# Sheaf pass: TensorE sums messages by source for 36 of 52 columns, GpSimd gathers all 52 and scatters 16

### What is the reference?

```python
xs, xd = (x[src], x[dst])
F_s = householder(reflection(xs, xd))
F_d = householder(reflection(xd, xs))
L_sd = -jnp.einsum('eki,ekj->eij', F_s, F_d)
...
coef = deg_inv_sqrt[src] * deg_inv_sqrt[dst]
msg_s = coef[:, None] * jnp.einsum('eij,ej->ei', L_sd, xd)
msg_d = coef[:, None] * jnp.einsum('eji,ej->ei', L_sd, xs)
out = x - jnp.zeros_like(x).at[src].add(msg_s) - jnp.zeros_like(x).at[dst].add(msg_d)
return jax.nn.relu(out)
```

### What was edited?

GpSimd gathers all 52 columns of a chunk and scatters only the last 16, one scatter after every third gather. The lookup on TensorE (`find`, `take`, the table pieces, the low and high one-hots) is gone. For the first 36 columns TensorE sums the messages by source: node number = 8 x eighth + place. VectorE multiplies each of the three bf16 pieces of a message with the one-hot of its place (8 x 16 = 128 columns, `mask`), and compares the 1568 eighths with that of each edge (`build_hot`). TensorE multiplies the first with the second, 128 x 392 in each of four banks of PSUM, which are kept through the whole pass (`add_by_source`). The sums are copied out, transposed and stored once at the end, and are a ninth table that `finish_sheaf` adds. `add_alike` serves 16 columns and is moved, with the source sums, to two turns after the chunk's network. The two new rows per edge are computed once in the setup.

```diff
@@ split_ids @@
+                for bits, shift, t in ((3, ALU.logical_shift_right, eighth), (7, ALU.bitwise_and, within)):
+                    o.link(dve.tensor_scalar(eighth_i[:, :], src[:, :], bits, None, shift))
+                    o.link(dve.tensor_copy(t[:, :], eighth_i[:, :]))
+                    dve.sem_inc(eighth_ready, 1)
...
-SPE = 36
-SJP = J - SPE
+SS = 36
+SC = J - SS
+STEPS = 18
+E8 = 8
+N8 = NP // E8
+AB = N8 // 4
...
@@ sheaf_pass, GpSimd @@
-                    for j in range(J):
-                        r = j % NSUM
-                        if not (first and j < NSUM):
-
-                            pool.wait_ge(summed[k][r], i * (16 * per_table) + 16 * (j // NSUM))
-                            pool.sem_inc(g.gate, 1)
-                        pool.indirect_dma_start(g.by_src[k][r], rows(to_row[k][:, j:j + 1]), to_add[k][:, j, 0:FD],
-                                                None, compute_op=ALU.add).then_inc(summed[k][r], 16)
-                        if gathers is not None and j % 3 == 2 and j // 3 < SJP:
-                            gather(gathers, j // 3)
...
+                    for j in range(J):
+                        if gathers is not None:
+                            gather(gathers, j)
+                        if scatters is not None and j % 3 == 1 and 4 <= j < 4 + 3 * SC:
+                            scatter(scatters, (j - 4) // 3, first)
...
@@ sheaf_pass, VectorE @@
-                    for n in range(NLO):
-                        last = dve.tensor_scalar(hot[:, n, :], low[a.k][:, q * QC * P:(q + 1) * QC * P],
-                                                 g.low_f[:, n:n + 1], None, ALU.is_equal)
...
-                    o.link(dve.tensor_tensor(picked[:, :, :, :],
-                                             found_ps[n % 2][:, :, 0:W * NHI].rearrange("p c (f h) -> p c f h", f=W),
-                                             high_hot[a.k][:, 2 * n:2 * n + 2, :].unsqueeze(2)
-                                             .to_broadcast([P, 2, W, NHI]), ALU.mult))
-                    dve.tensor_reduce(rows_t[a.k][:, SJP + 2 * n:SJP + 2 * n + 2, :], picked[:, :, :, :], AX.X,
-                                      ALU.add).then_inc(taken, 1)
...
+                def build_hot(a, n):
+
+                    S = a.c * STEPS + n
+                    if n == 0:
+                        dve.wait_ge(cuts_in[a.k], a.turn * 32 + 32)
+                    if not (early(a, 1) and n < 2):
+                        dve.wait_ge(hot_used, S - 1)
+                    for c in range(2):
+                        j = 2 * n + c
+                        last = dve.tensor_scalar(eighth_hot[n % 2][:, c, :], eighths[:, :],
+                                                 eighth_in[a.k][:, j:j + 1], None, ALU.is_equal)
+                    last.then_inc(hot_built, 1)
...
+                def mask(o, a, n):
+
+                    part, js = n // 2, slice(n % 2 * (SS // 2), (n % 2 + 1) * (SS // 2))
+                    if n == 0 and not early(a, 2):
+                        dve.wait_ge(hot_used, (a.c - 1) * STEPS)
+                    dve.wait_ge(shortened, a.c * 3 + part + 1)
+                    many = [P, SS // 2, E8, FD]
+                    last = dve.tensor_tensor(masked[a.k][:, part, js, :, :],
+                                             pieces[part][:, js, 0:FD].unsqueeze(2).to_broadcast(many),
+                                             within_hot[:, js, :].unsqueeze(3).to_broadcast(many), ALU.mult)
...
+                    for n in range(STEPS):
+                        if adds:
+                            build_hot(older(a), n)
+                        if moves and n == 0:
+                            begin(o, a)
+                        if adds and n == 3:
+                            find_places(o, older(a))
                         if reflects and 1 <= n <= 7:
                             reflect(o, old, n)
                         if reflects and n == 8:
-                            sum_by_dst(o, old, first=isinstance(old.turn, int) and old.turn == 0)
-                        if reflects and n == 14:
-                            find_places(o, old)
-                        if moves and n >= 9:
-                            compare(o, a, range((n - 9) * 6, min(J, (n - 8) * 6)))
+                            sum_by_dst(o, old)
+                        if reflects and n == 9:
+                            find_within(o, old)
+                        if reflects and 10 <= n <= 15:
+                            mask(o, old, n - 10)
+                        if moves and n >= 10:
+                            compare(o, a, range((n - 10) * 2, (n - 9) * 2))
                         if moves and n >= 6:
                             take_v(a, n - 6)
...
@@ sheaf_pass, TensorE @@
-                        for part in range(3):
-                            for k in range(NLO):
-                                last = pe.matmul(found_ps[n % 2][:, c, 0:W * NHI], hot[:, k, col * P:(col + 1) * P],
-                                                 short.column(part, k), start=part == 0 and k == 0,
-                                                 stop=part == 2 and k == NLO - 1)
...
+                def add_by_source(a, n):
+                    S = a.c * STEPS + n
+                    if n == 0:
+                        pe.wait_ge(masked_ready, a.c + 1)
+                    pe.wait_ge(hot_built, S + 1)
                     for c in range(2):
+                        for part in range(3):
+                            stationary = masked[a.k][:, part, 2 * n + c, :, :].rearrange("p l f -> p (l f)")
+                            for m in range(4):
+                                last = pe.matmul(by_src_ps[m][:, 0:AB], stationary,
+                                                 eighth_hot[n % 2][:, c, m * AB:(m + 1) * AB], start=False, stop=False)
+                    last.then_inc(hot_used, 1)
...
+                    for j in range(SC):
                         for n in range(3):
-                            last = pe.matmul(added_ps[:, j - CUTS[part], :], same[a.k][:, j, :], pieces[n][:, j, :],
+                            last = pe.matmul(added_ps[:, j, :], same[a.k][:, j, :], pieces[n][:, SS + j, :],
                                              start=n == 0, stop=n == 2)
...
+                def turn(a, moves=True, adds=True, first=False, spun=None):
+                    for n in range(STEPS):
+                        if adds:
+                            add_by_source(older(a), n)
+                        if adds and n == 1:
+                            add_alike(older(a), a.c if spun is None else spun)
                         if moves and 3 <= n <= 15:
                             spin(a, n - 3, first)
...
@@ finish_sheaf @@
-    tables = [t for ts in g.by_src for t in ts]
+    tables = [g.by_src_summed, *(t for ts in g.by_src for t in ts)]
```

More of the change, by code:

```diff
@@ L249, in _ @@
                 sp.dma_start(g.high_t.rearrange("(p j) o -> p (j o)", p=P), high[:, :]).then_inc(stored, 16)
-                sp.wait_ge(stored, 80)
+                sp.wait_ge(eighth_ready, 2)
+                sp.dma_start(g.eighth_d, eighth[:, :]).then_inc(stored, 16)
+                sp.dma_start(g.within_d, within[:, :]).then_inc(stored, 16)
+                sp.wait_ge(stored, 112)
             @block.vector
@@ L2085, in sheaf_pass @@
     MW = FD + 2
+    per_table = SC // NSUM
     with Stage(nc, name) as s:
@@ L2088, in sheaf_pass @@
         index = [s.sb(f"index{k}", [P, J], I32) for k in range(2)]
-        keep_in, src_in = ([s.sb(f"{n}{k}", [P, J]) for k in range(2)] for n in ("keep", "src"))
+        keep_in = [s.sb(f"keep{k}", [P, J]) for k in range(2)]
+        src_in = [s.sb(f"src{k}", [P, SC]) for k in range(2)]
         dst_in = [s.sb(f"dst{k}", [P, J, W]) for k in range(2)]
[L2091 to L2094, removed]
+        eighth_in, within_in = ([s.sb(f"{n}{k}", [P, SS]) for k in range(2)] for n in ("eighth", "within"))
+        all_src = s.sb("allsrc", [P, SC * P], I16)
+        same = [s.sb(f"same{k}", [P, SC, P], BF16) for k in range(2)]
         sums = [s.sb(f"sums{k}", [P, J, FD]) for k in range(2)]
[L2096 to L2099, removed]
         filled = [s.sb(f"filled{k}", [P, J, W]) for k in range(2)]
@@ L2130, in sheaf_pass, with older, early @@
         acc = by_edge(sums_d)
[L2131 to L2135, removed]
+        all_v = g.src16_d.rearrange("(c m) -> c m", m=J * P)
+        blocks = -(-N8 // P)
+        def older(a):
+            return At(a.turn - 1, a.k)
+        def early(a, c):
+            return isinstance(a.turn, int) and a.c < c
         first_marks(nc, g, name + "_m", marks, limits)
@@ L2162, in _ @@
                         turn(At(i, k))
+                sp.wait_ge(block_copied, blocks)
+                out = prod[:, :, :].rearrange("p j f -> p (j f)").rearrange("p (b w) -> p b w", w=P)
+                to = g.by_src_summed.rearrange("(h l) f -> h (l f)", l=E8)
+                whole = blocks - 1
```

(180 more changed lines are left out.)

178 lines of the change are left out of this document (73 added, 105 removed).

### What did one profiled run look like?

The page is one execution under the profiler, slowest core; times in us unless marked ns, Lnnn a source line. Parts: engine busy times, 40 slices in busy tenths (PEclk is TensorE's granted clock), DMA queues, the critical chain, the costliest instruction groups (busy, mean ns, idle before and its releaser), DMA issues. The chain is left out here.

```text
span 27030.9 us, 475054 instructions
## 1 busy us (share of the span) xinstructions
PE 22146.4 (82%) x173492; PEld 20097.6 (74%) x173492; DVE 20168.2 (75%) x43700; ACT 5925.6 (22%) x8221; POOL 16583.9 (61%) x15100
## 2 busy tenths in 40 slices
PE   0788859999949999789997588989898887388886
PEld 0677748888838888678886588888888886177775
DVE  4799968888847777667776466676766666499997
ACT  0555523333300000000000011111111111155553
POOL 1555556666645555556666388888888888455554
PEclk9999969999969999889998799999999998599998
DMA  4222211111111111111111122222222222522221
GB/s 82 69 75 75 72 43 40 44 44 43 43 30 34 33 32 35 26 37 32 32 32 26 26 40 35 40 35 35 40 35 40 35 40 25 135 67 68 68 68 47
DMA packets 1635166, 1257.52 MB, mean 47 GB/s; under 512 B 1246298, under 2 KB 1477268, under 8 KB 1591540
## 3 DMA queue, kind: packets, MB, share of 16 engines
q0 software_dynamic: 847008, 172.01, 10.4%
q1 hardware_dynamic: 676628, 626.01, 8.2%
q10 hardware_dynamic: 110016, 437.07, 4.2%
HBM read 768.36 MB, written 465.15 MB: 46 GB/s over the span
## 5 line engine op out<-in xcount | busy, mean ns | idle before, releaser
L964 PE MATMUL gat_e_found<-gat_e_parts,gat_e_lowhot 128*128 128x442 f32 (+1 forms) x27776 | 5652.4, 365 | 711.8 <-DVE gat_e_rows L928 592.2
L964 PEld LDWEIGHTS gat_e_found<-gat_e_parts,gat_e_lowhot 128*128 128x128 f32 x27776 | 5256.3, 194 | 1107.5 <-DVE gat_e_rows L928 742.1
L2428 PE MATMUL sheaf_e_found<-sheaf_e_parts,sheaf_e_lowhot 128*128 128x238 bf16 x46872 | 5291.4, 274 | 934.6 <-DVE sheaf_e_lowhot L2240 428.1
L2189 POOL DMA_INDIRECT bysrc<-sheaf_e_toadd,sheaf_e_torow x3224 | 5177.4, 1606 | 1334.8 <-issue 747.7
L2428 PEld LDWEIGHTS sheaf_e_found<-sheaf_e_parts,sheaf_e_lowhot 128*128 128x128 bf16 x46872 | 4700.5, 102 | 1371.6 <-issue 527.9
L751 POOL DMA_INDIRECT rgcn_e_rows<-rel_t,rgcn_e_index x3968 | 3753.1, 946 | 2841.6 <-DMA rgcn_e_rows<-rel_t,rgcn_e_index 1509.7
L1919 PEld LDWEIGHTS rgcn_e_found<-rgcn_e_parts,rgcn_e_lowhot 128*128 128x128 bf16 x52080 | 5039.9, 100 | 591.4 <-issue 516.3
L1919 PE MATMUL rgcn_e_found<-rgcn_e_parts,rgcn_e_lowhot 128*128 128x224 bf16 x52080 | 5261.5, 264 | 101.5 <-issue 94.8
L1082 POOL DMA_INDIRECT gat_e_rows<-att_t,gat_e_index x3968 | 3769.6, 950 | 2515.8 <-DMA gat_e_rows<-att_t,gat_e_index 1405.5
L2883 POOL DMA_INDIRECT typed_e_rows<-typed_t,typed_e_index x1736 | 1653.0, 952 | 1560.5 <-DMA typed_e_rows<-typed_t,typed_e_index 700.2
L964 PE MATMUL typed_e_found<-typed_e_parts,typed_e_lowhot 128*128 128x400 f32 x11904 | 2415.1, 356 | 44.4 <-DVEq L2773 44.4
(11 more groups left out here) (499 smaller groups left out, 26784.4 us busy)
## 6 DMA issues: line engine op xcount, KB each, us to landing
sheaf_e_allsrc<-src_d ACTq DMA_DIRECT2D x62, 1664.0 KB
typed_e_types<-in_type_t SPq DMA_DIRECT2D x62, 1536.0 KB
sumsatt<-gat_e_sums ACTq DMA_DIRECT2D x62, 1404.0 KB
rgcn_e_low<-low_d SPq DMA_DIRECT2D x124, 640.0 KB
typed_t<-typed_p_y SPq DMA_DIRECT2D x98, 765.0 KB
sheaf_e_low<-low_d SPq DMA_DIRECT2D x62, 1152.0 KB, 8.5
sumsatt<-gat_e_sums ACTq DMA_DIRECT2D x62, 1092.0 KB
gat_e_rows<-att_t,gat_e_index POOLq DMA_INDIRECT x3968
```

The costliest lines, as they stand in the source:

```text
L964: last = pe.matmul(self.found_ps[n % 2][:, c + b, 0:w], hot[:, k, col * P:(col + 1) * P], self.table.column(part, k)[:, b * w:(b + 1) * w] ...
L2189: pool.indirect_dma_start(g.by_src[k][r], rows(to_row[k][:, j:j + 1]), to_add[k][:, j, 0:FD], None, compute_op=ALU.add).then_inc(summed[k] ...
L2428: last = pe.matmul(found_ps[n % 2][:, c, 0:W * NHI], hot[:, k, col * P:(col + 1) * P], short.column(part, k), start=part == 0 and k == 0, ...
```

### How long did it take before?

| what | value |
|---|---|
| time, median of 3 | 27039.15 us |
| profiled execution | 27032.56 us, span 27030.9 us |
| PE (TensorE) busy | 22146.4 us, 82% |
| DVE (VectorE) busy | 20168.2 us, 75% |
| ACT (ScalarE) busy | 5925.6 us, 22% |
| POOL (GpSimd) busy | 16583.9 us, 61% |
| mean granted TensorE clock | 0.918 |
| sheaf pass, first load to last scatter | about 15109 to 23080 us of the span |

### What was expected?

GpSimd was taken to set the sheaf pass's pace; sixty chunks of 109 us plus about 400 us give about 6950 against 7970, with about 40 us more elsewhere. Forecast 26,150 us, range 25,850 to 26,520.

### Faster or slower?

Faster: a run takes 3.0% less time than it did.

| | before | after |
|---|---|---|
| time, median | 27046.82 us (8 runs) | 26231.41 us (8 runs, 26214.3 to 26252.32) |
| profiled span | 27030.9 us | 26201.6 us |
| sheaf pass, first load to the first load of the finish | 15109 to 23098, 7989 us | 15129 to 22140, 7011 us |
| typed pass (the layer after), first to last gather | 23606.6 to 26804.9, 3198 us | 22648.2 to 25975.6, 3327 us |
| mean granted TensorE clock | 0.918 | 0.920 |

The ratio is 0.970, 95% interval 0.9689 to 0.971: 815 us less. Between the two profiled executions there are 829 us less, and they split as follows: 978 less in the sheaf pass, 20 more ahead of it, 129 more in the typed pass, whose source the change does not touch; roundings make up the rest.

A forecast was written before the change was run, and what follows sets the result against it.

The forecast's parts named there:

- GpSimd was occupied without a break before (124 us a chunk), and scatters traded for gathers would lighten it: Sheaf pass: GpSimd sets the pace at 124.2 us a chunk; 36 scatters a chunk are replaced by 36 gathers.
- The products that replace the lookup are cheaper on TensorE: Sheaf pass, TensorE: 756 lookups (85.5 us a chunk) give way to 432 products (80 us); busy 112 to about 103 us.
- GpSimd needs 103 us a chunk afterwards, and its waits for earlier scatters vanish: Sheaf pass: 52 gathers at 1.11 + 0.29 us and 16 scatters at 1.61 + 0.23; waits for scatters should vanish.
- TensorE stalls behind long VectorE operations, and this makes the chunk 109 us: Sheaf pass, start of a chunk: three engines close together, coupled by two buffers, so some TensorE stalls; 109 us a chunk.
- VectorE stays under 95 us a chunk, with 34 us of comparisons: Sheaf pass: from 86 us, loses 19 of one-hots and 23 of picking, gains 34 of comparisons and at most 19.
- the bound of 19: Sheaf pass, VectorE: six products of 2304 elements a chunk take at most 19 us at the picking rate.
- Filling and draining cost 400 us: Sheaf pass: filling and draining the longer pipeline takes about 400 us on top of sixty chunks of 109 us.
- Everything else costs 40 us more: Outside the sheaf pass: new setup and read-out cost about 40 us.
- The strongest way to a slower kernel, comparisons at half rate, a chunk of 130 us and 27,450 us: Sheaf pass: slow comparisons, masks stalling TensorE behind them, VectorE pacing at 130 us; slower by over 0.2% had chance 0.04.

### Why was the prediction right, and where it was not?

The forecast was 26,150 us, range 25,850 to 26,520; measured were 26,231. The main cause of the gain is that a steady chunk of the sheaf pass takes 110.4 us in place of 124.1, and it does because two equally long chains were shortened together: the DMAs that GpSimd issues one after another, and TensorE with VectorE, which wait for each other. With GpSimd alone lightened the chunk stayed at 125.0 us. That GpSimd alone would have held it at about 124 is read from its profile, where it was busy for 1622.7 of 2000 us and the rest was gaps and waits for its own scatters; no run lightened the other chain alone. Over 62 chunks those 13.7 us are 849 us; the other 129 us of the pass's 978 lie, by difference, at its ends.

- **The sum and the forecast.** They do not agree. The terms of the prediction, 7970 us of the pass down to 6950 and 40 us more elsewhere, take 27,039 to 26,059 us; 26,150 was forecast, 91 us more, for which no term stands. The measured time lies 172 us above the sum and 81 above the forecast, so a part of the closeness is luck.
- **GpSimd was occupied without a break before (124 us a chunk), and scatters traded for gathers would lighten it.** Right, but only half of the cause. With GpSimd's new load put on the old TensorE and VectorE alone, the chunk took 125.0 us and the whole time fell by 123 us only. The prediction named GpSimd alone as what sets the pace and counted TensorE by its busy time, 112 us a chunk; it did not see that TensorE and VectorE, stopping each other, already needed 125. The busy time of an engine is a lower bound of its chain, not its length.
- **The products that replace the lookup are cheaper on TensorE.** Right: 78.0 us a chunk (1411.8 / 18.1) where 80 were forecast and the lookup took 85.5; TensorE's busy time is 100.6 us where 103 were forecast. With VectorE's share lighter as well, this chain takes 106 us, as the run with 12 gathers left out showed (106.1 us a chunk, GpSimd now waiting for VectorE).
- **GpSimd needs 103 us a chunk afterwards, and its waits for earlier scatters vanish.** The waits did vanish. The 103 are wrong, 110.5. The gather took 1.15 us where 1.11 were counted, the scatter 1.86 where 1.61 were, and the gap was 0.305 us before both where 0.29 and 0.23 were counted. The masks stretch them: with the place one-hot moved to PSUM, so that a mask reads one operand from SBUF, they took 1.02 and 1.67 us, and the chunk 106.2.
- **TensorE stalls behind long VectorE operations, and this makes the chunk 109 us.** The number came out within 2 us, the reason did not. With a third of the new products left out, TensorE's busy time fell by 392 us in 2000 and the time stayed at 26227.5 us. It is GpSimd that sets 110.4; the stalls of TensorE (9.7 us a chunk) are hidden behind it. Two errors, of a limit too low and of a stall in the wrong place, nearly cancelled: that is luck.
- **VectorE stays under 95 us a chunk, with 34 us of comparisons.** It was 74.4. The terms as stated add up to 97 us; the 36 narrow comparisons a chunk that the change drops were left out, and took 6.4 us (156.3 / 16.1 before less 59.0 / 18.1 after). The comparisons with the eighths were overestimated: 21.5 us (389.6 / 18.1). The old one-hots of 512 columns took 0.308 us each by busy time, the new comparisons of 1568 take 0.598. If both run at one rate, the two give an estimate of 0.17 us fixed and 0.275 ns a column, and scaling the short one by its columns carried the fixed part along three times. The masks took 15.3 us, under the bound of 19.
- **Filling and draining cost 400 us.** 7011 less 60 x 110.4 is 387: right.
- **Everything else costs 40 us more.** Wrong: 149. 20 lie ahead of the pass. 129 lie in the typed pass, unchanged in the source: 3198 us before, 3327 after. VectorE's code for it came to lie elsewhere: 83 memsets ahead of it, which move it, gave 3197 us and 26087.3 us in all; 128 of them left it at 3323. In 2000 us of that pass an instruction queue moved 91 packets where it took 3327 us and none where it took 3197, so it seems that parts of VectorE's loop are fetched anew in each iteration. Without these 129 us the measured time would have been 48 us below the forecast and not 81 above.
- **The strongest way to a slower kernel, comparisons at half rate, a chunk of 130 us and 27,450 us.** It did not arise: they ran faster than the rate that was feared, and than the one that was counted. By the prediction's own terms such a chunk gives about 27,310 us (60 x 130 + 400, against 7970, and 40 elsewhere).

### What carries over to other kernels?

When an engine is occupied without a break, ask what the next chain would take with its own mutual waits, not with its busy time alone: here it was 125 us against 124, and lightening the first alone gave nothing in the steady state. Add the terms of a forecast up once more before writing it down. Before adding VectorE operations with two operands in SBUF beside an engine that issues indirect DMAs back to back, look for a place in PSUM for the small operand; here that was worth about 4 us a chunk, and 10 us of GpSimd's own sum (110.5 to 100.2), the rest of which was hidden behind TensorE and VectorE. When a stage that was not touched changes its time, compare the packets of the instruction queues and the gaps without a releaser before explaining it by data.

### What did the runs show of the hardware that was not expected?

- A gather that GpSimd issues while VectorE runs a tensor_tensor with both operands in SBUF mostly ends about 0.8 us after that has ended, as if held until then: 2.12 us beside a mask and 0.95 us beside a reduction. Of the gathers of the pass that start inside a mask, nine in ten end so. In the finish of the layer, a gather issued at 22158.65, after the start at 22158.39 of an f32 sum of 1568 columns (1.79 us), took 2.35 us, and its neighbours 0.94 to 0.95. The gathers of 2000 us that start inside a mask take 2.02 us on average; with one of the two operands in PSUM, 0.95 us, and the mean of all gathers fell from 1.154 to 1.023 us. The Trainium skill, "SBUF — State Buffer", section "Who interferes with whom", says that a VectorE instruction with two SBUF inputs contends with a GpSimd instruction that reads SBUF; the trace agrees, with those numbers. The same section infers that tensor_tensor does not hold up the making of descriptors; for indirect DMAs, which read their row numbers from SBUF, the runs here show GpSimd held up all the same, and the measurement decides.
- VectorE's loop in the typed pass took 3197 or 3198 us in four programs and 3323 to 3347 us in four, with 229 to 290 and 396 or 397 packets on the second instruction queue. In 2000 us of it the first four moved no packet on that queue and the other four 91 to 93. Its first VectorE instruction has number 5531 in two of the first four, and 5448, 5450 or 5576 in the others. What exactly decides between the two was not worked out; that moving the code by 83 instructions restores it, and by 128 does not, was measured.
- With a third of the products left out, TensorE was busy for 1429 us of 2000 in place of 1821 and was granted a lower clock in that stretch, 0.85 on average in place of 0.96, and a product of 392 columns took 197 ns of busy time (1016.2 / 5158) in place of 180 (1411.8 / 7824). So less work on TensorE freed less time there than its share: here that cost nothing, because TensorE was waiting anyway.
